# A decoder layer on one core: moving the opening loads to another queue, splitting the self-attention weights straight from PSUM, and splitting the cross-attention weights inside the batch loop

**Profiler page.** One profiled execution on the slowest core, in us unless ns is written; L12 is line 12 of the kernel. 1 busy time (PEld: TensorE's weight loads), 2 busy tenths in 40 slices (PEclk: granted clock), 3 DMA queues, 4 the chain that ended last, 5 costly groups with the idle time before them and its releaser, 6 DMA issues. The chain is left out here.

```text
span 1221.5 us, 29151 instructions
## 1 busy us (share of the span) xinstructions
PE 1123.2 (92%) x8775; PEld 967.0 (79%) x8775; DVE 879.1 (72%) x2777; ACT 755.0 (62%) x1779; POOL 418.3 (34%) x453
## 2 busy tenths in 40 slices
PE   2998898399999999989999989999999986899996
PEld 2877777278888888878888878888888866899996
DVE  3998897687777787867787857787876755555555
ACT  2998997377666766756776756776766754222222
POOL 4554453134433434433433432533433424000000
PEclk9999999699999999999999999999999996899998
DMA  5000021000000000000000000000000000000001
GB/s 172 7 6 5 5 87 40 1 1 1 1 2 1 2 2 2 1 4 2 2 2 1 2 4 2 1 1 1 2 2 1 2 1 1 1 1 0 0 1 35
DMA packets 11403, 12.31 MB, mean 10 GB/s; under 512 B 1152, under 2 KB 9344, under 8 KB 11136
## 3 DMA queue, kind: packets, MB, share of 16 engines
q1 hardware_dynamic: 8032, 5.90, 1.7%
q10 hardware_dynamic: 3232, 4.73, 1.2%
HBM read 9.57 MB, written 1.05 MB: 9 GB/s over the span
## 5 line engine op out<-in xcount | busy, mean ns | idle before, releaser
L803 POOL TENSOR_TENSOR xk_parts<-k_raw,xk_parts 64x768 fp32r<-64x768 f32 x128 | 236.5, 1848 | 444.2 <-DVE xk_parts L895 444.2
L919 DVE CUSTOM_DVE_ANT_0 xmasked<-ps,bar 128x768 f32<-128x768 f32 x256 | 244.2, 954 | 6.0 <-issue 1.6
L852 ACT ACTIVATE xprobs<-xmasked,xlow 128x768 f32<-128x768 f32 x256 | 238.1, 930 | 6.1 <-issue 5.3
L999 PE MATMUL ps<-xk_parts,xq_parts 128*128 128x512 f32 (+1 forms) x1024 | 232.9, 349 | 4.5 <-DVE xq_parts L900 2.7
L1005 PE MATMUL ps<-ident,xprobs 128*128 128x128 f32 x1536 | 215.0, 276 | 1.5 <-DVE xprobs_t L924 1.1
L999 PEld LDWEIGHTS ps<-xk_parts,xq_parts 128*128 128x128 f32 x1024 | 175.1, 190 | 28.9 <-DVE xq_parts L900 3.2
L1016 PE MATMUL ps<-xprobs_t,xvals 128*64 128x256 f32 x1536 | 179.9, 383 | 1.1 <-ACT xprobs_t L858 1.1
L1005 PEld LDWEIGHTS ps<-ident,xprobs 128*128 128x128 f32 x1536 | 169.3, 140 | 9.4 <-DVE xprobs_t L924 1.3
L1016 PEld LDWEIGHTS ps<-xprobs_t,xvals 128*64 128x64 f32 x1536 | 104.7, 137 | 57.9 <-issue 10.5
L924 DVE COPY xprobs_t<-ps 128x768 f32<-128x768 f32 x128 | 121.6, 950 | 4.5 <-PE ps L1005 4.5
L112 DVE MEMSET xspare<- 128x1 f32 x256 | 15.1, 59 | 148.5 <-PE ps L999 114.6
(11 more groups left out here) (183 smaller groups left out, 2395.4 us busy)
## 6 DMA issues: line engine op xcount, KB each, us to landing
w_up<-in_L_ffn_w SPq DMA_DIRECT2D x2, 1024.0 KB, 6.8
raw_kv<-in_L_xattn_Wkv ACTq DMA_DIRECT2D x1, 1024.0 KB, 5.3
x_in<-in_x SPq DMA_DIRECT2D x8, 128.0 KB, 2.2
out<-state SPq DMA_DIRECT2D x4, 256.0 KB, 2.6
raw_q<-in_L_xattn_Wq ACTq DMA_DIRECT2D x1, 512.0 KB, 6.6
keep_all<-in_mask_BxS_bk ACTq DMA_DIRECT2D x1, 512.0 KB, 14.0
wout<-in_L_xattn_Wout ACTq DMA_DIRECT2D x1, 512.0 KB, 6.7
w_up<-in_L_ffn_sw SPq DMA_DIRECT2D x2, 128.0 KB, 4.0
```

What stands on the lines that cost most here:

```text
L803: pool.tensor_tensor(k_parts[dst, i // 2 % 2, h, :], k_raw[src, :], k_parts[src, i // 2 % 2, h, :].bitcast(F32), ALU.subtract).then_inc(k_ ...
L852: nc.scalar.activation(probs[:, i % 4, :], masked[:, i % 4, :], ACT.Exp, scale=-1.0, bias=low[:, i % 4:i % 4 + 1], accum_out=sums[:, pair ...
L919: dve.tensor_tensor_reduce(masked[:, i % 4, :], slot(slots.place("S", i), KEYS), bar[:, par, :], 1.0, 3e38, ALU.add, ALU.min, low[:, i % 4 ...
L999: last = nc.tensor.matmul(slot(s, hi - lo, lo), q_parts[:, pair % 2, h, part, t * P:(t + 1) * P], k_parts[:, pair % 2, h, lo:hi], start=pa ...
```

**Timings so far.**

| what | value |
|---|---|
| median of three executions | 1219.97 us (1219.35 to 1221.01) |
| span of the profiled execution | 1221.5 us |
| busy over the span: PE / DVE / ACT / POOL | 92% / 72% / 62% / 34% |
| outputs of self-attention added to the state (L609), first and last start | 57.9 and 213.0 us, eight of them |
| `q_head` on POOL (L459, 128x256) | 615 ns each, 128 of them |
| DMA in the first 20 us | 262 GB/s, then 1 GB/s from 20 to 31 us |
| `x_in` (128 KB), median from issue to landing | 2.2 us |
| `ctx_all`, `keep_all`, from issue to landing | 13.4 and 14.0 us |

**Reference program.**

```python
q = split_heads(jnp.einsum('bsd,kd->bsk', x, q_proj_weight))
k = split_heads(jnp.einsum('bsd,kd->bsk', x, k_proj_weight))
v = split_heads(jnp.einsum('bsd,kd->bsk', x, v_proj_weight))
scores = jnp.einsum('bhtc,bhkc->bhtk', q, k) * scale
scores = jnp.where(causal, scores, -jnp.inf)
out = jnp.einsum('bhtk,bhkc->bhtc', jax.nn.softmax(scores, axis=-1), v)
out = out.transpose(0, 2, 1, 3).reshape(B, S, d_k)
x = _layernorm(x + jnp.einsum('bsv,dv->bsd', out, o_proj_weight))
```

**Patch.** SP now issues `wq`, `wv`, `wo`, then the small vectors, the context and the cross-attention weights; ACT issues only the first batch's tokens and `wk`. The output weights of cross-attention, the router and the mask are issued by SP behind the last load of tokens in the loop. PE transposes `wq` and `wk` four times each, so that PSUM holds them spread; ACT rounds them from PSUM and DVE subtracts. `wo` is transposed and copied in batch 0 of the loop. The cross-attention weights are rounded and subtracted by POOL, 128 columns of each of the three in every batch.

```diff
@@ -328,9 +328,8 @@
     mem = ExitStack()
     x_in = sb(mem, "x_in", [P, 2, T, D])
     raw = sb(mem, "raw", [P, 4, D])
-    wt = sb(mem, "wt", [P, 3, D])
-    wt_hi = sb(mem, "wt_hi", [P, 3, D], F32R)
-    wt_lo = sb(mem, "wt_lo", [P, 3, D], F32R)
+    wv_hi = sb(mem, "a_wv_hi", [P, D], F32R)
+    wv_lo = sb(mem, "a_wv_lo", [P, D], F32R)
     aq_hi, aq_lo, ak_hi, ak_lo = (
         sb(mem, n, [P, SG, 4, 32], F32R) for n in ("aq_hi", "aq_lo", "ak_hi", "ak_lo"))
     wo_pad = sb(mem, "wo_pad", [P, SH, 32])
...
@@ -405,24 +405,39 @@
         "EXP": (SH, 3), "PT": (SH // 2, 6.75), "K": (SG, -1.75), "Q": (SG, -3), "R": (SG, 11.25),
         "T": (1, -3.5)})
     pool_order = Order(B, SH, {
-        "Q_HEAD": (SH, 1.25), "WIDE": (SG, 10.75)})
+        "Q_HEAD": (SH, 1.25), "WIDE": (SG, 10.75), "SPLIT": (3, 6.5)})
     banks = Turns(pe_order, full, BANKS)
 
     x_rows = m.x.rearrange("b (j p) d -> b p j d", p=P)
+
+    def wide_of(a):
+        return a[:, :, :, :].rearrange("p g r c -> p (g r c)")
 
     with nc.Block() as block:
 
         @block.sync
         def _(sp):
-            for i, w in enumerate((m.wq, m.wk, m.wv, m.wo)):
+            for i, w in ((0, m.wq), (2, m.wv), (3, m.wo)):
                 sp.dma_start(raw[:, i, :], w).then_inc(loaded_w, 16)
+            for n, w_in in enumerate((m.g1, m.b1, m.g2, m.b2)):
+                sp.dma_start(gb[:, n:n + 1], w_in.rearrange("(p o) -> p o", o=1)).then_inc(loaded_rest, 16)
+            sp.dma_start(ctx_all[:, :, :], m.ctx.rearrange("b (j p) d -> p (b j) d", p=P)).then_inc(loaded_b, 16)
+            for w_in, o in ((m.xwkv, raw_kv[:, :]), (m.xwq, raw_q[:, :])):
+                sp.dma_start(o, w_in).then_inc(loaded_kv, 16)
 
             def load(kind, b, par, i):
 
+                if isinstance(b, int) and b == 0:
+                    return
                 wait(sp, added, b - 1)
                 wait(sp, loaded_x, 16 * b)
                 sp.dma_start(x_in[:, par, :, :], x_rows[b]).then_inc(loaded_x, 16)
             Order(B, SH, {"LOAD": (1, -SH)}).run(sp, load, 2)
+
+            sp.dma_start(wout[:, :, :], m.xwout.rearrange("(r p) d -> p r d", p=P)).then_inc(loaded_rest, 16)
+            sp.dma_start(w_rt[:, :], m.w_router).then_inc(loaded_rest, 16)
+            sp.dma_start(keep_all[:, :, :], m.mask.rearrange("b c -> (b c)").partition_broadcast(P)
+                         .rearrange("p (b c) -> p b c", b=B)).then_inc(loaded_rest, 16)
 
             for n, (shared, routed) in enumerate(((m.sw1, m.w1), (m.sw3, m.w3))):
                 sp.dma_start(m.w_up[:, n, 0, :], shared).then_inc(m.loaded_up, 16)
@@ -444,12 +459,7 @@
             pool.affine_select(out=causal[:, P:S], in_=causal[:, P:S], compare_op=ALU.is_ge, fill=BIG,
                                base=0, pattern=[[-1, P]], channel_multiplier=1).then_inc(consts, 1)
 
-            dst = ((m.wk_lo[:, :], raw_kv[:, 0:INNER], m.wk_hi[:, :]),
-                   (m.wv_lo[:, :], raw_kv[:, INNER:2 * INNER], m.wv_hi[:, :]),
-                   (m.wq_lo[:, :], raw_q[:, :], m.wq_hi[:, :]))
-            for i, (lo, whole, hi) in enumerate(dst):
-                pool.wait_ge(cross_hi, i + 1)
-                pool.tensor_tensor(lo, whole, hi.bitcast(F32), ALU.subtract).then_inc(cross_lo, 1)
+            splits = ((m.wk_hi, m.wk_lo, raw_kv, 0), (m.wv_hi, m.wv_lo, raw_kv, INNER), (m.wq_hi, m.wq_lo, raw_q, 0))
 
             def emit(kind, b, par, i):
                 if kind == "Q_HEAD":
@@ -459,6 +469,13 @@
                     pool.tensor_tensor(q_head[:, i % 4, :], q_parts[:, g % 2, :].bitcast(F32),
                                        head_of[:, i % HG:i % HG + 1].broadcast_to([P, S]),
                                        ALU.mult).then_inc(q_head_ready, 1)
+                if kind == "SPLIT":
+                    hi, lo, whole, at = splits[i]
+                    cols, src = bass.ds(b * P, P), whole[:, bass.ds(b * P + at, P)]
+                    pool.wait_ge(loaded_kv, 32)
+                    pool.tensor_copy(hi[:, cols], src).then_inc(cross_hi, 1)
+                    pool.wait_ge(cross_hi, b * 3 + i + 1)
+                    pool.tensor_tensor(lo[:, cols], src, hi[:, cols].bitcast(F32), ALU.subtract).then_inc(cross_lo, 1)
                 if kind == "WIDE":
                     n = b * SG + i
                     wait(pool, full["R"], n - 1)
@@ -471,19 +488,12 @@
 
         @block.scalar
         def _(act):
-            for w_in, o in ((m.xwkv, raw_kv[:, :]), (m.xwq, raw_q[:, :])):
-                act.dma_start(o, w_in).then_inc(loaded_kv, 16)
-            for n, w_in in enumerate((m.g1, m.b1, m.g2, m.b2)):
-                act.dma_start(gb[:, n:n + 1], w_in.rearrange("(p o) -> p o", o=1)).then_inc(loaded_rest, 16)
-            act.dma_start(ctx_all[:, :, :], m.ctx.rearrange("b (j p) d -> p (b j) d", p=P)).then_inc(loaded_b, 16)
-            act.dma_start(keep_all[:, :, :], m.mask.rearrange("b c -> (b c)").partition_broadcast(P)
-                          .rearrange("p (b c) -> p b c", b=B)).then_inc(loaded_rest, 16)
-            act.dma_start(wout[:, :, :], m.xwout.rearrange("(r p) d -> p r d", p=P)).then_inc(loaded_rest, 16)
-            act.dma_start(w_rt[:, :], m.w_router).then_inc(loaded_rest, 16)
-            act.wait_ge(loaded_kv, 32)
-            nc.scalar.activation(m.wk_hi[:, :], raw_kv[:, 0:INNER], ACT.Copy).then_inc(cross_hi, 1)
-            nc.scalar.activation(m.wv_hi[:, :], raw_kv[:, INNER:2 * INNER], ACT.Copy).then_inc(cross_hi, 1)
-            nc.scalar.activation(m.wq_hi[:, :], raw_q[:, :], ACT.Copy).then_inc(cross_hi, 1)
+            act.dma_start(x_in[:, 0, :, :], x_rows[0]).then_inc(loaded_x, 16)
+            act.dma_start(raw[:, 1, :], m.wk).then_inc(loaded_w, 16)
+            act.wait_ge(wt_full, 1)
+            nc.scalar.activation(wide_of(aq_hi), bank(0), ACT.Copy, scale=-SCALE).then_inc(wt_hi_done, 1)
+            nc.scalar.activation(wide_of(ak_hi), bank(1), ACT.Copy).then_inc(wt_hi_done, 1)
+            nc.scalar.activation(wv_hi[:, :], bank(2, P), ACT.Copy).then_inc(wt_hi_done, 1)
 
             def emit(kind, b, par, i):
                 if kind == "T":
...
@@ -539,19 +549,13 @@
                                    AX.XY, ALU.add))
             dve.wait_ge(loaded_w, 64)
             link(dve.tensor_copy(wo_pad[:, :, 0:SD], raw[:, 3, :].rearrange("p (h c) -> p h c", h=SH)))
-            dve.wait_ge(wt_full, 1)
-            dve.tensor_scalar(wt[:, 0, :], bank(0, P), -SCALE, None, ALU.mult)
-            link(dve.tensor_copy(wt[:, 1:3, :].rearrange("p a b -> p (a b)"), bank(0, 2 * P, P)))
-            link(dve.tensor_copy(wt_hi[:, :, :], wt[:, :, :]))
-            link(dve.tensor_tensor(wt_lo[:, :, :], wt[:, :, :], wt_hi[:, :, :].bitcast(F32), ALU.subtract))
-            for hi, lo, n in ((aq_hi, aq_lo, 0), (ak_hi, ak_lo, 1)):
-                for dst, src in ((hi, wt_hi), (lo, wt_lo)):
-                    last = dve.tensor_copy(dst[:, :, :, :], src[:, n, :].bitcast(F32).rearrange("p (g c) -> p g c", g=SG)
-                                           .unsqueeze(2).broadcast_to([P, SG, 4, 32]))
-            last.then_inc(weights, 1)
-            dve.wait_ge(wt_full, 2)
-            dve.tensor_copy(wo_t[:, :, :].rearrange("p g d -> p (g d)"), bank(2, SG * D)).then_inc(weights, 1)
-            dve.wait_ge(loaded_b, 16)
+            dve.wait_ge(wt_hi_done, 1)
+            dve.scalar_tensor_tensor(out=wide_of(aq_lo), in0=bank(0), scalar=-SCALE, in1=wide_of(aq_hi).bitcast(F32),
+                                     op0=ALU.mult, op1=ALU.subtract).then_inc(weights, 1)
+            dve.wait_ge(wt_hi_done, 2)
+            dve.tensor_tensor(wide_of(ak_lo), bank(1), wide_of(ak_hi).bitcast(F32), ALU.subtract).then_inc(weights, 1)
+            dve.wait_ge(wt_hi_done, 3)
+            dve.tensor_tensor(wv_lo[:, :], bank(2, P), wv_hi[:, :].bitcast(F32), ALU.subtract).then_inc(weights, 1)
 
             def emit(kind, b, par, i):
                 if kind == "V":
@@ -591,6 +595,10 @@
                     dve.wait_ge(full["PT"], b * SH + h + 1)
                     wait(dve, pv_done, b * SG + g - 1)
                     dve.tensor_copy(probs_t[:, h % RING, :], bank(banks.place("PT", h), PV_COLS)).then_inc(pt_dve, 1)
+                if kind == "RECIP" and isinstance(b, int) and b == 0 and i == 0:
+                    dve.wait_ge(wt_full, 2)
+                    dve.tensor_copy(wo_t[:, :, :].rearrange("p g d -> p (g d)"), ps[:, O_BANK + 1, 0:SG * D]
+                                    ).then_inc(weights, 1)
                 if kind == "RECIP":
                     n = b * SG + i
                     dve.wait_ge(exp_done, T * HG * (n + 1))
@@ -610,6 +618,7 @@
                                       bank(banks.place("OUT", 0), T * D).rearrange("p (t d) -> p t d", t=T),
                                       x_in[:, par, :, :], ALU.add).then_inc(added, 1)
                 if kind == "STATS":
+                    dve.wait_ge(loaded_b, 16)
                     for j in range(CT):
```

(28 more changed lines are left out.)

**Estimate beforehand.** The prediction took the opening to be a chain through ACT. About 11.3 us gained at the first score, less about 1 us in batch 0, gave about 10 us: 1209.8 us, range 1206.5 to 1214.0.

**After the run.** Faster: a run takes 1.2% less time than it did.

The changed kernel took 1205.18 us (median of four, 1204.94 to 1206.48) against 1219.66 us of the kernel before: a ratio of 0.988 with a 95% interval from 0.9867 to 0.9892, or 14.5 us less. Timed a second time beside the kernel before, it took 1205.84 against 1219.62 us, ratio 0.9889 (0.9872 to 0.9905), 13.8 us less. One execution among all that follow, of 2217.34 us in the kernel without splits, was in a slow state and is left out of every figure.

A forecast was written before the change was run, and what follows sets the result against it.

The forecast's parts named there:

- the mechanism: Opening: a chain through ACT of load issues, table load and cross-attention weight roundings delays the first projection until 20.98 us.
- the gain passes to the end: After the opening: later stages keep their work, so the gain at the first score, less about 1 us, remains.
- the small weights land near 4.5 us: Opening: weights issued by 2 us as before and landing 2.2 us later; before, PE waited until 8.83 us.
- the first projection at about 11.2 us: Opening, on PE: weights' landing, transposes, table load, roundings and DVE's remainders lead to this start, 9.8 us earlier.
- ACT's table load, 1.28 us: Opening, on ACT: adds 1.28 us before the first projection if it stays behind the wait.
- nine transposes: Opening, on PE: nine weight transposes at 0.87 us per three take 2.6 us.
- The roundings: Opening, on ACT: two roundings of 512 columns at some 0.6 us each, and one narrow one.
- the sum: Opening: with POOL free, the first score follows the projection by about 3.4 instead of 4.9 us; gain about 11.3 us.
- 1 us taken off for batch 0: Batch 0: about 1 us lost to the output weights' transposes and copy and a short POOL stall on cross-attention weights.
- the splits fit into POOL's idle time: Loop: six small POOL instructions per batch, about 0.3 us each, fit beside POOL's 15.39 busy of 30 us.
- The outcome that the prediction feared: Loop: late loads and POOL's splits hold up `q_head` 1.5 us in each of eight batches; 1221 us; slower 0.04.
- a change in the loop: Self-attention loop, first to last output: later stages keep their work, so no gain was counted there.

**Why the time fell, and why by more than forecast.**

**Main cause.** In the kernel before, the first projection (20.98 us) waited for ACT, which issued the large loads until 15.76 us, loaded its table and rounded the cross-attention weights for 3.1 us; POOL's remainders of the same weights then held the first score until 25.91 us.

```profile
14.00 1.76 ACTq L482 DMA_DIRECT2D w_rt<-in_L_ffn_w_router  x1
...
17.09 1.06 ACT L484 ACTIVATE wk_hi<-raw_kv 128x1024 fp32r<-128x1024 f32 x1
18.05 1.04 ACT L485 ACTIVATE wv_hi<-raw_kv 128x1024 fp32r<-128x1024 f32 x1
...
19.00 1.04 ACT L486 ACTIVATE wq_hi<-raw_q 128x1024 fp32r<-128x1024 f32 x1
19.94 0.36 ACT L491 ACTIVATE xt_hi<-ps 128x256 fp32r<-128x256 f32 x1
```

The change takes both jobs off this path, the first score starts at 12.36 us, 13.55 us earlier, and the time falls by 14.5 us, or 13.8 us in a second measurement. Either job, put back, holds the first score up again: with the loads issued by ACT again the kernel took 1216.98 us against 1220.31 us of the kernel before, its first score at 24.29 us; with the cross-attention weights split ahead of the loop again it took 1220.95 us, its first score at 27.09 us, and nothing was gained. In the second of these runs ACT stood for 10.54 us until weights landed that the new order of the loads brings late, so it prices the splits together with that order; the splits alone were not priced.

**Right: the mechanism, and that the gain passes to the end.** The prediction held that the opening was a chain through ACT, and it carried what the first score gains, less 1 us, to the end, with the later stages at the work they had. The first output of self-attention came 13.0 us earlier, the first of cross-attention 14.4 us.

**Right: the small weights land near 4.5 us.** They landed by 4.26 us. They took 2.2 to 2.5 us from issue to landing; in the kernel before, with the large loads issued from ACT at the same time, 3.8 to 6.6 us; and with these loads put back on ACT the last of the four took 7.0 us. The last one before and after the change (KB, us from issue to landing):

```profile
raw<-in_L_attn_o_proj_weight SPq DMA_DIRECT2D x1, 64.0 KB, 6.6
...
raw<-in_L_attn_o_proj_weight SPq DMA_DIRECT2D x1, 64.0 KB, 2.5
```

The Trainium skill says of DMAs issued from different queues that they run on the same 16 DMA engines and interleave (Trainium Kernel Development and Optimization, Key Constraints); these landings agree.

**Wrong: the first projection at about 11.2 us.** It came at 9.11 us, and this is the step that failed first. The prediction's sum put ACT's table load, 1.28 us, on the path, between PE's transposes and ACT's first rounding, "if it stays behind the wait". It did not stay there: it ran from 1.78 to 3.06 us, right behind ACT's last issue, while ACT had nothing to do until 6.45 us. That term was 0 and not 1.28 us. In the kernel before, the load stood at 15.79 us, right behind ACT's issues, and with the issues put back on ACT it stood at 17.08 us. The rest was small: nine transposes took 2.15 us and not 2.6, and the weights came 0.24 us sooner than forecast. The roundings, at 0.60, 0.59 and 0.28 us, were as forecast. At the first score the sum said 11.3 us, the trace 13.55.

**Too large: 1 us taken off for batch 0.** The prediction took it off for the transposes and copy of the output weights, moved into batch 0, and for a stall of POOL. POOL did stand for 2.15 us until the cross-attention weights landed at 18.1 us (forecast: 19 us) and PE for 0.95 us behind it, but from first score to first output batch 0 lost only 0.55 us. With the splits left out it lost nothing, and nothing either with the loads on ACT, where the weights had landed before the first split; both kernels have the moved transposes. The two errors together (2.25 and 0.45 us) turn the sum of 10.3 us into the 13.0 us seen at the first output.

**Right: the splits fit into POOL's idle time.** Left out of the loop, they saved nothing that the time shows: 0.9888 of the kernel before without them, 0.988 and 0.9889 with them. Each pair took 0.29 and 0.46 us on POOL (forecast: 0.3 each). The outcome that the prediction feared, `q_head` held up in every batch until the gain is eaten, did not come: POOL waited for the weights once, in batch 0.

**Put at nothing: a change in the loop.** From the first to the last output, self-attention took 155.1 us before and 153.8 and 153.3 us in the two profiles of the changed kernel; the prediction put no gain there. With these 1.3 us and the 13.0 us at the first output, the last output came 14.3 us earlier, which is the size of the 14.5 and 13.8 us measured. The difference goes with TensorE's granted clock, as the first stretch of the loop shows, before and after (length; busy us of PE, PEld, DVE, ACT, POOL; mean granted clock; DMA share; GB/s):

```profile
58.40:103.00 44.60, 40.46 (x379) 33.80 (x378) 39.56 (x220) 40.55 (x161) 22.35 (x38) 0.96 0.03 8
...
45.40:90.00 44.60, 40.10 (x386) 33.15 (x385) 39.95 (x227) 41.05 (x164) 26.60 (x50) 1.00 0.03 8
```

In the kernel before, the clock fell from its upper level, 2.4 GHz, to its lower one, 1.2 GHz, behind a stall of PE of 2.1 us: it was 0.83 over the 10 us from 92.9 us, about 1.7 us of work at full speed by an estimate from that figure. In the changed kernel the stall is there, of 2.3 us, and the clock stayed at 1.00. In the traces of all eight runs, the kernel before, the changed kernel twice and its five variants, the loop took 153.3 to 153.8 us with one such fall and 154.3 to 155.4 us with two. Why the change takes one fall away was not settled.

**Worth nothing in the opening: the split of the self-attention weights from PSUM by two engines.** With these weights copied, split and spread by DVE alone, as before the change, the first score came at 12.46 and 12.23 us, against 12.36 and 12.46 us. That kernel was still 1.7 us slower side by side, 1207.57 against 1205.84 us; its loop had the second fall of the clock and took 155.4 us from first to last output instead of 153.3 us. So what this part of the change gives comes in the loop, by a way that nobody forecast and that stays open.

**The two profiles overstate the gain.** Their spans differ by 18.4 us, the medians by 14.5 us. The kernel before was profiled in an execution of 1221.5 us, longer than the longest of all those timed (1221.11 us). Of the surplus, 3.5 us arise from the first to the last output of cross-attention, whose code is the same: 654.5 us before and 651.0 us after. In seven of the eight traces the granted clock fell twice in that stretch, to 0.83 over the 10 us from 719.7 us in the kernel before; only in the first profile of the changed kernel was it 1.00 at the same place, and in the second profile of that kernel it was 0.83 again and the stretch took 652.8 us. So that fall comes and goes between executions of one kernel.

**What to carry to other kernels.**

In an opening like this one, follow the queue of the engine that does the first step of the loop: whatever stands in it ahead of that step, issues of loads and preparation for later stages alike, delays it, and removing one blocker can leave the next in place. Load first, and alone, what the first step needs; put preparation for a later stage into the idle time of an engine inside the loop, and let it wait there for its data; load that data early enough, and not even the wait is left. When a table load, or anything without inputs, stands ahead of a wait, price it by where the engine will be when it gets there, not by where it stood in the profile before. And leave room in the range of a forecast for the loop behind the opening: here it took 153.3 to 155.4 us in eight traces of kernels that differ ahead of it and in a few small steps within it.

**What the runs showed of the hardware.**

The issue of a load can hold its engine for microseconds, and here the load right behind the context did so each time: the mask took ACT 8.29 us to issue there (8.10 us in the kernel that put it back) and `raw_kv` took SP 5.29 us. Elsewhere the same issues were short: 0.43 us for the mask on SP, 1.1 us behind the issue of the 512 KB of output weights, and 0.42 us for `raw_kv` at the head of ACT's queue. So another load on its way is not enough to hold the engine; what in the context's load does it, the runs do not show.

A DVE copy from SBUF to SBUF that started beside a run of POOL memsets ended only behind the last of them, at 7.67 us: it took 3.34 us instead of 0.23. The Trainium skill (SBUF — State Buffer, "SBUF: two separate sides") says that GpSimd and a DVE operation in a two-port mode take a shared pair of ports under an exclusive lock, for a whole instruction, while the other blocks. The trace agrees, if this copy ran in such a mode, which it does not show; and it shows more than that: the copy was not let in at any of the three borders between four consecutive memsets.

The table load took 1.28 us wherever it stood. The Trainium skill (ScalarE: Activation LUTs, "What ACT_TABLE_LOAD costs") gives about 1283 ns, which agrees; what it adds for a drain at a switch of tables is not to be seen at this first load.

The same stall of PE did not always bring the clock down. Some 35 us behind the first output PE waited for 2.0 to 2.4 us in all eight traces; behind it the granted clock fell to the lower level in five, and stayed at the upper one in three.
